# Moving the second half's normalisation, the routing and the bias term to later units in a fused attention and mixture-of-experts kernel

### What is the reference?

```
x = x + attention(layernorm(x), ...)          # 16 heads of 64, 1024 tokens of width 128 in a batch row
n = layernorm(x)
route_w = softmax(n @ Wr + br)                # 8 experts
mask    = the two largest of route_w
routed  = route_w * mask / sum(route_w * mask)
h       = relu(n @ W1[e] + b1[e])             # width 512, every expert on every token
x = x + sum over e of routed[e] * (h @ W2[e] + b2[e])
```

### What does the change do?

Routing is cut after the search for the largest weights; the second piece comes two units after the first (units 6 and 8, and 33 and 35). The second half's attention normalisation, residual, normalisation and transpose go from units 10, 15, 19, 21 to 11, 17, 22, 25. Its logits go from unit 24 to 28, its shift and exponential four units later too, and its routing from 28 to 33. The transposes of the routing weights come at units 13 and 45 instead of 11 and 42, the b2 products at 15 and 47 instead of 12 and 44. The b2 term is added to the result after the second expert instead of after the first. The amount of work is unchanged.

```diff
-LOGITS, LOGITS_SHIFTED, LOGITS_EXP, ROUTING = (1, 24), (2, 25), (4, 27), (6, 28)
-ROUTING_T, B2_TERM = (11, UNITS + 10), (12, UNITS + 12)
+LOGITS, LOGITS_SHIFTED, LOGITS_EXP, ROUTING = (1, 28), (2, 29), (4, 31), (6, 33)
+ROUTING_REST, ROUTING_T, B2_TERM = (8, 35), (13, UNITS + 13), (15, UNITS + 15)
-LAST_CTX, LAST_OUT, NORM_B, RESIDUAL_B, NORMALISE_B, X2_B = 5, 8, 10, 15, 19, 21
+LAST_CTX, LAST_OUT, NORM_B, RESIDUAL_B, NORMALISE_B, X2_B = 5, 8, 11, 17, 22, 25
...
                     ins = nc.vector.max(top[:, t, :], pr[:, t, :])
                 link(ins)
 
+            def routing_rest(a):
+                tt = slice(HT * a, HT * (a + 1))
+                tiles = range(HT * a, HT * (a + 1))
+                wide = [P, HT, EXPERTS]
                 link(nc.vector.memset(top[:, tt, 2:8], -1.0))
...
             def add_b2(a):
-                dve.wait_ge(s_cb, EXPERTS * a + 1)
+                dve.wait_ge(s_cb, EXPERTS * a + 2)
...
             def add_expert(ge):
-                if e == 1:
+                if e == 2:
                     dve.wait_ge(s_acc, a + 1)
...
                 if u == ROUTING[0]:
                     routing(0)
+                if u == ROUTING_REST[0]:
+                    routing_rest(0)
...
                 if u == ROUTING[1]:
                     routing(1)
+                if u == ROUTING_REST[1]:
+                    routing_rest(1)
```

### Where does the old version spend its time?

How to read it: one execution, slowest core, us unless ns; L and a number is a source line. 1 busy time by engine, 2 the same in 40 slices (tenths; PEclk the granted TensorE clock), 3 DMA queues, 4 the chain that set the end, 5 groups by cost and what they waited for, 6 DMA issues and landing times.

```text
span 246.7 us, 8490 instructions; the slowest of 8 cores (241.9 to 246.7 us)
## 1 busy us (share of the span) xinstructions
PE 231.8 (94%) x3065; PEld 170.4 (69%) x3065; DVE 176.6 (72%) x316; ACT 151.8 (62%) x231; POOL 170.2 (69%) x137
## 2 busy tenths in 40 slices
PE   6499969999999999999999999999999899889995
PEld 6454526656666665675676566788999688779994
DVE  1848785868988878978888789873737668563433
ACT  2249766558576676765857747576644566567671
POOL 5726597979949687496774968896334647665562
PEclk9959999999999999999999999999999999999999
DMA  5912647606403803720610440000000000000000
GB/s 127 277 60 55 157 98 210 237 3 148 131 0 75 209 4 102 167 96 5 156 40 3 99 97 3 3 0 3 3 4 3 4 1 3 3 1 25 3 3 21
DMA packets 10263, 16.26 MB, mean 66 GB/s; under 512 B 1896, under 2 KB 5744, under 8 KB 10224
## 3 DMA queue, kind: packets, MB, share of 16 engines
q1 hardware_dynamic: 9680, 15.55, 23.8%
q10 hardware_dynamic: 544, 0.18, 0.3%
HBM read 7.06 MB, written 0.26 MB: 30 GB/s over the span
## 4 chain that ended last, share of the span: by engine, by line
PE 79%; DVE 5%; issue 4%; ACT 3%; SPq 3%; DMA 3%; POOL 1%; ACTq 0%; DVEq 0%; POOLq 0%
PE psum L538 11%; PE psum L534 10%; PE psum L498 10%; PE psum L575 6%; PE psum L577 6%; PE psum L573 6%; PE psum L742 3%; PE psum L744 3%; PE psum L743 3%; PE psum L718 3%; PE psum L722 3%; PE psum L719 2%; PE psum L462 2%; PE psum L468 2%; PE psum L465 2%
## 5 line engine op out<-in xcount | busy, mean ns | idle before, releaser
L1018 POOL TENSOR_TENSOR probs_lo<-probs 128x1024 f16<-128x1024 f32 x49 | 98.1, 2010 | 37.6 <-ACT probs L882 36.6
L1110 DVE TENSOR_REDUCE mcol<-psum 128x1 f32<-128x1024 f32 x64 | 77.1, 1219 | 13.4 <-PE psum L498 12.8
L882 ACT ACTIVATE probs<-psum 128x1024 f32<-128x1024 f32 x64 | 65.5, 1024 | 30.2 <-PE psum L534 27.7
L573 PE MATMUL psum<-v_ext,probs 128*128 128x65 f16 x512 | 53.7, 193 | 0.0
L575 PE MATMUL psum<-v_ext,probs 128*128 128x64 f16 x512 | 53.7, 195 | 0.0
L577 PE MATMUL psum<-v_ext,probs_lo 128*128 128x65 f16 x512 | 53.5, 191 | 0.0
L573 PEld LDWEIGHTS psum<-v_ext,probs 128*128 128x128 bf16 x512 | 47.8, 97 | 5.8 <-issue 0.3
L575 PEld LDWEIGHTS psum<-v_ext,probs 128*128 128x128 bf16 x512 | 47.7, 97 | 5.4
L577 PEld LDWEIGHTS psum<-v_ext,probs_lo 128*128 128x128 f16 x512 | 47.6, 99 | 0.0
L1033 POOL TENSOR_TENSOR h_lo<-h 128x256 f16<-128x256 f32 x48 | 29.7, 625 | 14.8 <-ACT h L916 13.8
L916 ACT ACTIVATE h<-psum,cols_sb 128x256 f32<-128x256 f32 x64 | 29.9, 474 | 15.4 <-PE psum L722 13.7
(11 more groups left out here) (117 smaller groups left out, 434.3 us busy)
## 6 DMA issues: line engine op xcount, KB each, us to landing
stage<-late SPq DMA_DIRECT2D x9, 512.0 KB, 5.3
k_stack<-k_nat SPq DMA_DIRECT2D x28, 128.0 KB, 2.4
k_one<-k_nat SPq DMA_DIRECT2D x14, 128.0 KB, 2.4
q_both<-q_nat SPq DMA_DIRECT2D x14, 128.0 KB, 2.5
stage<-w_rest SPq DMA_DIRECT2D x3, 384.0 KB, 8.0
q_both<-q_nat SPq DMA_DIRECT2D x14, 64.0 KB, 2.0
xb<-x SPq DMA_DIRECT2D x2, 256.0 KB, 4.8
stage<-w_first SPq DMA_DIRECT2D x2, 128.0 KB, 5.9
```

Source lines behind the costliest of these rows:

```text
L573: pe.matmul(o, ph, v[:, 0:HEAD + 1], start=(kt == 0 and t == 0), stop=False, skip_group_check=True)
L882: nc.scalar.activation(probs[:, g % RING, :], unit_banks(("scores", g)).rearrange("p a b -> p (a b)"), ACT.Exp, scale=SCALE).then_inc(s_ex ...
L1018: nc.gpsimd.tensor_tensor(probs_lo[:, g % RING, :], p, high_half(p), ALU.subtract).then_inc(s_lop, 1)
L1110: nc.vector.reduce_max(mcol[:, pair % 2, h, t:t + 1], unit_banks(("max", m)), AX.XY).then_inc(s_red, 1)
```

### What were the times without the change?

| | |
|---|---|
| time, median of 3 runs (range) | 247.64 us (245.64 to 247.93) |
| the profiled execution's own time | 248.26 us |
| its span, slowest core (fastest core) | 246.7 us (241.9 us) |
| granted TensorE clock, slowest core | 0.986; 1.00 in every stretch from 190 us on |
| busy in the span: PE, DVE, ACT, POOL | 231.8, 176.6, 151.8, 170.2 us |
| PE busy, 196 to 241 us (45 us) | 42.47 us |
| second half's residual and statistics on DVE (L1196 to L1051) | 205.62 to 207.80 us |
| the GpSimd power that follows it (L1005) | 207.95 to 208.72 us |

### Did it help?

New time over old: 0.9879, so faster.

The changed kernel takes 243.68 us in the median of 6 runs (242.78 to 245.32), the kernel before 247.74 us in the median of its 6 runs beside them. Five of those lie between 245.64 and 247.93 us; the sixth, 275.29 us, was in a slower state and is not compared. The ratio of the times is 0.9879 with a 95% interval of 0.9851 to 0.9908, so about 3.0 us less (2.3 to 3.7).

A forecast was written before the change was run, and what follows sets the result against it. TensorE was taken to set the time, busy 42.47 of 45 us from 196 to 241 us. Waits removed, 2.4 us, less 0.2 to 0.3 us of crowding, gave net 2.2 us: 247.64 to 245.4 us, range 244.0 to 246.7.

The forecast's parts named there:

- 2.4 us of waits removed: On TensorE from 196 to 241 us: three of four waits go, 0.24 + 1.15 + 1.01 us.
- 0.2 to 0.3 us of new crowding: VectorE around units 11 to 18: residual and statistics ahead of the third expert's addition, GpSimd's low halves held, 0.2 to 0.3 us.
- The wait of 1.01 us behind the routing: TensorE at 221.11 us, first product into the bank the sixth expert's addition frees: cutting the routing removes 1.01 us.
- The wait of 1.15 us ahead of the x2 transpose: Second half's x2 transpose, at 210.29 instead of 209.14 us: moved four units back, it loses its 1.15 us wait.
- the room that the chain itself got: Second half: normalisation moves three units, the x2 transpose four; both chains behind it were to get room.
- The routing's first transpose, 0.24 us: Transpose of the routing weights on TensorE: coming two units later, its 0.24 us of idle time goes.
- The logits' wait: TensorE's fourth wait, 0.34 us: stays, since the distance from transpose to logits is the same.
- The way to the other side: Slower: crowding makes third expert's addition and GpSimd's low halves each over 1 us late, weights too; 248.1 us, no separate chance.

### Why was the prediction right?

**The main cause.** The change took three waits away from TensorE, which is the engine that sets the time in the expert stage. That stage, from the first hidden product to the last addition, went from 51.65 to 49.20 us on the mean of the cores, 2.45 us less; the whole kernel from 247.74 to 243.68 us, a ratio of 0.9879 (0.9851 to 0.9908), about 3.0 us with an interval from 2.3 to 3.7. The 2.45 us lie inside it. Nothing in the traces ties the other 0.5 us to the change: what stands ahead of the stage is the same program, and the stage starts at 189.1 us on the mean core before and 189.0 after. The time is that of the slowest core; the mean span of the eight cores fell by 2.5 us in the two profiled executions (243.4 to 240.9) and by 2.7 us over all that are compared (243.5 in 22 executions, 240.8 in 6).

**The prediction was 245.4 us, with a range of 244.0 to 246.7 us**: a gain of 2.2 us, from 2.4 us of waits removed less 0.2 to 0.3 us of new crowding. The ratio measured puts the same 247.64 us at 244.6, inside the range, but the predicted gain of 2.2 us lies just under the measured interval, and the gain of 1.2% is on the side to which the prediction gave 0.40, against 0.56 for less than 1%. The median itself, 243.68 us, lies below the lower end of the range, which was set around a sum of TensorE's waits; the slowest core's own scatter (242.78 to 245.32 us in six runs) is nearly as wide as the range. The direction and the mechanism were right; its terms one by one:

- *The wait of 1.01 us behind the routing goes.* Right, and it was the hardest to read, since the profile named GpSimd. With the routing in one piece again and all else as changed, the stage was 50.29 us, 1.09 more, and the wait was back at 1.02 us. With the second routing in one piece but placed behind the addition instead of ahead of it, the stage was 49.25 us with no such wait. And GpSimd, in the kernel before, had been done with the low half in question by 218.99 us, 2 us before the product started. So it was the expert's addition, held up by the routing on VectorE, that TensorE waited for; the cut of the second half's routing (the first half's cut showed no gain) is one way to let it through, and moving the whole routing two units is another that does as well. The Trainium skill, "TensorE: Matmul & The Clock Gate", section "Architectural detail: the array is 16× 32×32, not 1× 128×128", says that VectorE's queue is strictly first in, first out. The trace with the routings whole agrees: the held addition starts at 221.00 us, right after the routing's last instruction, which starts at 220.51, and TensorE goes on 0.85 us later.
- *The wait of 1.15 us ahead of the x2 transpose goes.* Right in size. The kernel before with only the x2 transpose, the logits and the second routing moved later had a stage of 50.50 us, 1.15 less. The prediction also counted on the room that the chain itself got, and that part was wrong: with the normalisation chain put back to its old units in the changed kernel the stage was 49.12 us against 49.20. Only the distance to the transpose counts. At its new units the chain's normalisation starts 17.73 us into the stage, at the old ones 16.50; that spent 1.2 of the 2.6 us by which the transpose moved, and the transpose was left with 0.16 us of waiting where with the old units there is none.
- *The routing's first transpose, 0.24 us.* Mis-sized: this was the idle time in the bracket. The time lost is 201.55 - (200.83 + 0.33) = 0.39 us from the start of the three matmuls ahead of it. The two larger waits had been sized this way, this one had not.
- *The logits' wait stays.* Right but for 0.09 us: 0.50 us lost before (213.03 - 212.20 - 0.33) and 0.41 after (212.09 - 211.35 - 0.33).
- *0.2 to 0.3 us of crowding*, new waits where VectorE holds up the third expert's addition and GpSimd its low halves. Right in size by luck. New waits there came to 0.06 us (0.02 in unit 22, the first whose second product needs that addition, and 0.04 in unit 23); the rest, 0.16 us, is what was left of the x2 transpose's old wait, which the prediction had struck out whole. The way to the other side, crowding grown into whole waits and 248.1 us, did not come about: in the changed kernel the third expert's addition ends at 207.02 us, and the largest delay around it is 0.04 us.

With these sizes the sum closes: 0.39 + 1.15 + 1.01 + 0.09 - 0.16 - 0.06 = 2.42 us, against 2.45 read.

**The cut alone was not free.** Made in the kernel before with no other move, it gave a stage of 50.79 us, 0.86 less and not 1.01 or more: a low half now stands between the pieces of the first routing too, the routing weights come later, and their transpose lost 0.64 us instead of 0.39. The two units that the change adds ahead of that transpose take up both; with them, and both routings whole, the transpose did not wait either.

**The b2 term's move** between the second and third expert brings no time of its own that the traces show; it follows from the later product. VectorE adds the term one unit after the product, so at unit 16, and the second expert is added at 14. The order of before, with the second addition waiting for a term that comes after it on the same engine, could not run. That was read from the program and not tried.

### What carries over to other kernels?

- When one engine's in-order list holds up another, ask which of the pieces behind the long one is wanted soonest. A long piece may stay whole if it is put just behind that piece; cutting it is worth only what the order is worth.
- Size a wait from start to start, less the usual spacing of what ran before it, not by the idle time in brackets: 1.15, 1.01 and 0.39 us here against 0.99, 0.86 and 0.24. And if the named releaser had finished long ago, find by program order which other semaphore the instruction waits on.
- In a software pipeline move the consumer, not the whole chain: distance is what removes a wait, and a producer moved along with it spends that distance.

### What did the runs show of the hardware?

Most of the cores' spread in one execution goes with TensorE's granted clock early in the kernel. Windows of the kernel before, core 4 (the slowest, 246.7 us), and then core 5 (the fastest, 241.9 us); columns: stretch, length, busy us and instructions of PE, PEld, DVE, ACT and POOL, granted clock, DMA share, GB/s:

```profile
7.50:10.00 2.50, 0.45 (x5) 0.26 (x3) 2.29 (x12) 0.81 (x3) 2.33 (x3) 1.00 0.99 282
10.00:12.50 2.50, 1.38 (x11) 1.25 (x12) 2.26 (x6) 0.60 (x1) 2.19 (x5) 0.81 1.07 322
12.50:15.00 2.50, 2.50 (x10) 1.90 (x11) 1.06 (x2) 1.33 (x2) 0.00 (x0) 0.50 0.37 131
15.00:20.00 5.00, 5.00 (x17) 1.97 (x16) 2.25 (x3) 2.96 (x5) 1.64 (x1) 0.66 0.06 14
```
```profile
7.50:10.00 2.50, 1.65 (x15) 1.48 (x14) 2.26 (x8) 0.87 (x3) 2.33 (x5) 1.00 0.90 231
10.00:12.50 2.50, 1.54 (x13) 1.15 (x12) 1.59 (x3) 0.84 (x3) 0.91 (x2) 1.00 0.94 345
12.50:15.00 2.50, 2.50 (x13) 1.01 (x12) 1.78 (x3) 2.50 (x5) 1.64 (x1) 1.00 0.17 53
```

Core 4 was busy for 0.45 of the 2.5 us from 7.5 us on, and fell to half clock (1.2 of 2.4 GHz) after that; core 5 was busy for 1.65 us there and kept the full clock. Core 4's stage begins at 192.21 us, core 5's at 187.46. The two cores whose granted clock was 0.83 over the 10 us from 10 on began it at about 190.2. The five with the full clock began it between 187.46 and 189.01, so that up to 1.5 us of the spread is not the clock's. The 4.8 us between these two cores are twice what the change brought.

The same can fall on the expert stage. In the run with both routings whole, core 1 took 51.55 us for a stage that took the others 50.16 to 50.38; TensorE had been busy for 1.07 of the 2 us from 188 on, where the stage's first transposes wait, and then:

```profile
188.00:190.00 2.00, 1.07 (x8) 0.65 (x8) 1.55 (x5) 0.77 (x2) 1.89 (x1) 1.00 0.00 0
190.00:192.00 2.00, 2.00 (x24) 1.62 (x22) 1.79 (x4) 1.29 (x3) 1.35 (x2) 0.69 0.05 12
192.00:194.00 2.00, 2.00 (x33) 1.82 (x31) 0.09 (x1) 0.51 (x2) 0.67 (x2) 0.50 0.00 0
194.00:196.00 2.00, 2.00 (x31) 1.73 (x29) 0.89 (x3) 0.96 (x4) 0.42 (x1) 0.96 0.00 0
```

One fall of the clock cost at least 1.2 us there, half of the change's gain, and on a single core of eight. What made it fall is open: the seven others run the same program and kept the full clock there, and two of them had been busy for less, 0.92 of the 2 us from 186 on and 0.95 of those from 190 on.
